# A mixture-of-experts layer: routed experts computed densely for every token, or on sorted blocks of token and expert pairs

## The diff under test

The routed experts are no longer computed for every token. After the top-4 choice each (token, expert) pair gets a slot: TensorE counts, with a triangular matrix of ones, how many earlier tokens chose the same expert, VectorE turns the counts into slots such that each block of 128 slots belongs to one expert, and 32 small matmuls of one-hot matrices write the list of token numbers, 128 x 47. 47 blocks hold the 4096 pairs in any case that can occur. For each block GpSimd issues an indirect DMA that gathers 128 token rows (256 values and the 16 routing weights) from DRAM; they are transposed by TensorE, split, multiplied by the expert's gate and up weights (352 columns), silu and product follow, the result is transposed and split again, multiplied by the down weights (256 columns), scaled by each row's weight, and added by an indirect, accumulating DMA into one of two sums in DRAM, taken in turns. An adding DMA waits for the one before it on the same sum. The expert of a block is read by TensorE from a list. All 16 experts' split weights are held in SBUF. At the end both sums are read back and added to `hid`. The shared experts stay as they were, split into their own weights. `hid + x1` is replaced by starting one sum from `x1`.

```diff
...
-NM_R = NE * EI // P
-NM = SH_TILES + NM_R
-GM = 5
-NMG = NM // GM
+RAWS = 5
 FPACK = 3 * D
+GU = 2 * EI
+EPACK = DC * GU + 2 * D
+ESLOT = 2 * EPACK
+RAW_SLOTS = 4
+NB = (T * TOPK + NE * (P - 1)) // P
+LIST = NB + NB % 2
+XROW = D + NE
+ACCS = 2
+TRASH = P
+ACC_SETS = 16 * (ACCS + 1)
+EARLY = 4
 LN_EPS, RMS_EPS = 1e-5, 1e-6
...
+        zero = space.act[:, 0:1, :]
+        sp.wait_ge(keep["made"], 4)
+        for k in range(1, ACCS):
+            sp.dma_start(keep["acc"][k].rearrange("(p a) n -> p a n", p=P), zero.to_broadcast([P, TT + 1, D])
+                         ).then_inc(keep["acc_set"], 16)
+        sp.dma_start(keep["acc"][0][T:T + TRASH, :], space.act[:, 0, :]).then_inc(keep["acc_set"], 16)
+        sp.wait_ge(hid_ready, 1)
+        sp.dma_start(keep["acc"][0][0:T, :].rearrange("(i p) n -> p i n", p=P), keep["x1"][:]
+                     ).then_inc(keep["acc_set"], 16)
+        with sp.Fori(2, NG + 1) as g:
...
+        for e in range(EARLY):
+            load(e)
+        for i in range(TT):
+            store_rows(i)
+        sp.wait_ge(routed, WEIGHTS)
+        sp.dma_start(rows_dram[:, D:XROW].rearrange("(i p) n -> p i n", p=P), wf[:]).then_inc(rows_stored, 16)
+        for e in range(EARLY, NE):
+            load(e)
+        for k in range(ACCS):
+            sp.wait_ge(added[k], 16 * ((NB - k + ACCS - 1) // ACCS))
+        for i in range(TT):
+            for k in range(ACCS):
+                sp.dma_start(space.sums[:, k, i, :], acc[k][i * P:(i + 1) * P, :]).then_inc(sum_loads[i][0], 16)
...
+        def gather(b):
+            if b >= 3:
+                pool.wait_ge(bx_turned, X_CHUNKS + b - 2)
+                pool.wait_ge(mixed, b - 2)
+            nc.gpsimd.indirect_dma_start(xg[:, b % 3, :], None, rows_dram,
+                                         bass.IndirectOffsetOnAxis(ap=space.take[:, b:b + 1], axis=0)
+                                         ).then_inc(ld_x[b % 3], 16)
+        def scatter(b):
+            pool.wait_ge(by_done, DOWNS + b + 1)
+            if b >= ACCS:
+                after_adds(pool, b - ACCS)
+            nc.gpsimd.indirect_dma_start(acc[b % ACCS], bass.IndirectOffsetOnAxis(ap=space.put[:, b:b + 1], axis=0),
+                                         yb[:, b % 4, :], None, compute_op=ALU.add).then_inc(added[b % ACCS], 16)
...
+        pool.wait_ge(routed, SLOTS)
+        for s in range(V_PAIRS, TT * TOPK):
+            nc.gpsimd.tensor_scalar(hot[:, s, :], space.row_no, row_of(s), None, ALU.is_equal).then_inc(pool_step, 1)
+            nc.gpsimd.tensor_scalar(tokens[:, s, :], space.block_no, block_of(s), token_of(s), ALU.is_equal, ALU.mult
+                                    ).then_inc(pool_step, 1)
+        low(4)
+        low(5)
+        expert_low(3)
+        pool.wait_ge(routed, TAKE)
+        pool.wait_ge(rows_stored, 16 * (TT + 1))
+        for b in range(3):
+            gather(b)
+        pool.wait_ge(bounds_ready, 2 + 2)
+        nc.gpsimd.tensor_tensor(mine[:], started[:], ended[:], ALU.subtract).then_inc(pool_step, 1)
+        for b in range(3, 5):
+            gather(b)
+        pool.wait_ge(routed, PUT)
+        pool.wait_ge(keep["acc_set"], ACC_SETS)
+        for t in range(NB + 3):
+            if t + 5 < NB:
+                gather(t + 5)
+            if t >= 3:
+                scatter(t - 3)
         for i in range(TT):
-            nc.gpsimd.tensor_tensor(hid[:, i, :], hid[:, i, :], x1[:, i, :], ALU.add).then_inc(x_added, 1)
-        rest(4, 4, slice(0, 2 * D), wh_done, w_done)
-        for k in range(GM):
-            rest(k, k, slice(2 * D, 3 * D), dh_done, d_done)
-        for k in range(GM):
-            rest(GM + k, k, slice(0, 2 * D), wh_done, w_done)
-        with pool.Fori(1, NMG) as g:
-            for k in range(GM):
-                for kd in DOWN_AT[k]:
-                    rest(g * GM + kd, kd, slice(2 * D, 3 * D), dh_done, d_done)
-                rest(g * GM + (k + GM), k, slice(0, 2 * D), wh_done, w_done)
+            pool.wait_ge(sum_loads[i][0], sum_loads[i][1] + 16 * ACCS)
+            nc.gpsimd.tensor_tensor(space.sums[:, 0, i, :], space.sums[:, 0, i, :], space.sums[:, 1, i, :], ALU.add
+                                    ).then_inc(joined, 1)
...
+        def ranks():
+            pe.wait_ge(routed, CHOSEN)
+            flat = space.chosen
+            nc.tensor.matmul(ps[:, RANK_BANK, 0:(TT + 1) * NE], space.below, flat, start=True, stop=False,
+                             skip_group_check=True)
+            for j in range(1, TT + 1):
+                mm = nc.tensor.matmul(ps[:, RANK_BANK, j * NE:(TT + 1) * NE], space.ones, flat[:, 0:(TT + 1 - j) * NE],
+                                      start=False, stop=(j == TT), skip_group_check=True)
+            mm.then_inc(rank_ready, 1)
...
+        def list_tokens():
+            for s in range(TT * TOPK):
+                if s < V_PAIRS:
+                    pe.wait_ge(hot_v, s // (2 * TOPK) + 1)
+                else:
+                    pe.wait_ge(pool_step, MARKED)
+                mm = nc.tensor.matmul(ps[:, LIST_BANK, 0:LIST], hot[:, s, :], tokens[:, s, :], start=(s == 0),
+                                      stop=(s == TT * TOPK - 1), skip_group_check=True)
+            mm.then_inc(listed, 1)
...
+        gate_up(0)
+        turn(1)
+        summed(pe, 6)
+        gate_up(1)
+        logits(1)
+        gate_up(2, turn_logits)
+        gate_up(3)
+        ranks()
+        gate_up(4)
+        gate_up(5)
+        for i in range(TT // 2):
+            down(i)
+        list_tokens()
+        for i in range(TT // 2, TT):
+            down(i)
+        def turn_rows(b):
+            pe.wait_ge(ld_x[b % 3], 16 * (b // 3 + 1))
+            if b < 2:
+                pe.wait_ge(dn_free, b + 1)
+            else:
+                pe.wait_ge(bx_low, X_CHUNKS + b - 1)
+            for c in range(DC):
+                mm = nc.tensor.transpose(ps[:, T_BANK + b % 2, c * P:(c + 1) * P], xg[:, b % 3, c * P:(c + 1) * P],
+                                         ident[:])
+            mm.then_inc(bx_turned, 1)
+        def weights_of(b):
+            place = nc.tensor.value_load(space.place[:, b:b + 1], min_val=0, max_val=NE - 1)
+            return ew[:, bass.ds(place, 1), :].rearrange("p a n -> p (a n)")
+        def gate_up_rows(b, mine):
+            if b < EARLY:
+                pe.wait_ge(el_pool, b + 1)
+            elif b < NE:
+                pe.wait_ge(el_vec, b + 1 - EARLY)
+            if b < 2:
+                pe.wait_ge(dn_free, 3 + b)
+            else:
+                pe.wait_ge(act_done, A_TILES + b - 1)
+            pe.wait_ge(bx_low, X_CHUNKS + b + 1)
+            out = ps[:, G_BANK + b % 2, 0:GU]
+            for c in range(DC):
+                high = mine[:, c * GU:(c + 1) * GU]
+                low = mine[:, EPACK + c * GU:EPACK + (c + 1) * GU]
+                mm = three_passes(nc, out, [x[:, b % 2, c, :] for x in bx], (high, low), c == 0, c == DC - 1)
+            mm.then_inc(gu_ready, 1)
+        def turn_act(b):
+            pe.wait_ge(act_done, A_TILES + b + 1)
+            if b >= 2:
+                pe.wait_ge(ba_low, b - 1)
+            elif b == 0:
+                pe.wait_ge(routed, TAKE)
+                pe.wait_ge(routed, PUT)
+            for c in range(2):
+                mm = nc.tensor.transpose(ps[:, A_BANK + b % 2, c * P:(c + 1) * P], act_rows[:, b % 2, c * P:(c + 1) * P],
+                                         ident[:])
+            mm.then_inc(ba_turned, 1)
+        def down_rows(b, mine):
+            pe.wait_ge(ba_low, b + 1)
+            if b >= 2:
+                pe.wait_ge(by_done, DOWNS + b - 1)
+            for c in range(2):
+                at = DC * GU + c * D
+                mm = three_passes(nc, ps[:, Y_BANK + b % 2, 0:D], [x[:, b % 2, c, :] for x in ba],
+                                  (mine[:, at:at + D], mine[:, EPACK + at:EPACK + at + D]), c == 0, c == 1)
+            mm.then_inc(by_ready, 1)
+        turn_rows(0)
+        turn_rows(1)
+        pe.wait_ge(routed, PLACE)
+        held = {}
+        for t in range(NB + 2):
+            if t < NB:
+                held[t] = weights_of(t)
+                gate_up_rows(t, held[t])
+            if t + 2 < NB:
+                turn_rows(t + 2)
+            if 1 <= t <= NB:
+                turn_act(t - 1)
+            if t >= 2:
+                down_rows(t - 2, held.pop(t - 2))
...
+        def high_rows(b):
+            act.wait_ge(bx_turned, X_CHUNKS + b + 1)
+            if b >= 2:
+                act.wait_ge(gu_ready, A_TILES + b - 1)
+            nc.scalar.activation(bx[0][:, b % 2, :, :].rearrange("p c n -> p (c n)"), ps[:, T_BANK + b % 2, 0:D],
+                                 ACT.Copy).then_inc(bx_high, 1)
+        def silu_rows(b):
+            act.wait_ge(gu_ready, A_TILES + b + 1)
+            if b >= 2:
+                act.wait_ge(ba_turned, b - 1)
+            nc.scalar.activation(act_rows[:, b % 2, 0:EI], ps[:, G_BANK + b % 2, 0:EI], ACT.Silu
```

(250 more changed lines are left out.)

500 lines of the change are left out of this document (198 added, 302 removed).

## What the kernel has to compute

```python
hid = hidden_states + attn_out
x2 = rmsnorm(hid, ln2_w).reshape(-1, h)
logits = x2 @ gate_w.T
probs = jax.nn.softmax(logits, axis=-1)
top_w, top_i = jax.lax.top_k(probs, TOPK)                  # TOPK = 4
top_w = top_w / jnp.sum(top_w, axis=-1, keepdims=True)
wfull = jnp.sum(jax.nn.one_hot(top_i, E) * top_w[..., None], axis=1)      # E = 16
gu = jnp.einsum('th,eih->tei', x2, w1)                     # w1: 16 x 352 x 256
g, u = (gu[..., :I], gu[..., I:])                          # I = 176
act = jax.nn.silu(g) * u
down = jnp.einsum('tei,ehi->teh', act, w2)                 # w2: 16 x 256 x 176
routed = jnp.einsum('te,teh->th', wfull, down)
sgu = x2 @ sh_gu_w.T
shared = jax.nn.silu(sgu[..., :SHI]) * sgu[..., SHI:] @ sh_down_w.T       # SHI = 352
return hid + (routed + shared)                             # then a layer norm
```

## Baseline

| | |
|---|---|
| time, median of 3 | 772.6 us (772.11 to 774.5) |
| profiled execution, span | 770.4 us |
| expert stage in it | about 545 to 770 us |
| busy over the span | TensorE 95%, VectorE 74%, ScalarE 60%, GpSimd 45% |
| 640 to 680 us (40.00 us) | PE 39.64, weight load 34.78, DVE 23.34, ACT 15.43, POOL 10.13 us busy, granted clock 1.00 |
| DMA over the span | 59.02 MB, 16 engines busy 25.0% for the main queue |

### Its profile

The page is one execution under the profiler, slowest core; times in us unless marked ns, Lnnn a source line. Parts: engine busy times, 40 slices in busy tenths (PEclk is TensorE's granted clock), DMA queues, the critical chain, the costliest instruction groups (busy, mean ns, idle before and its releaser), DMA issues.

```text
span 770.4 us, 12306 instructions
## 1 busy us (share of the span) xinstructions
PE 733.2 (95%) x4036; PEld 572.4 (74%) x4036; DVE 568.5 (74%) x1222; ACT 458.4 (60%) x1022; POOL 343.4 (45%) x305
## 2 busy tenths in 40 slices
PE   7996899999989999999999999998999999999996
PEld 3443455455546888898889989987879888888986
DVE  3689999998899678847884876677665655647376
ACT  4699869777765467727763675475753433425153
POOL 1006989999779733513432443132334222313130
PEclk9998999999999999999999999999999999999999
DMA  8022433433221200000010110000318551515101
GB/s 326 17 76 80 111 111 96 127 102 108 68 88 57 81 29 29 29 28 29 29 56 0 45 37 28 22 22 27 117 32 226 143 159 48 162 50 169 48 0 55
DMA packets 25212, 59.02 MB, mean 77 GB/s; under 512 B 3616, under 2 KB 5152, under 8 KB 25040
## 3 DMA queue, kind: packets, MB, share of 16 engines
q1 hardware_dynamic: 25024, 58.21, 25.0%
q10 hardware_dynamic: 144, 0.26, 0.1%
HBM read 57.21 MB, written 1.25 MB: 76 GB/s over the span
## 4 chain that ended last, share of the span: by engine, by line
PE 52%; issue 18%; DVE 13%; POOL 11%; ACT 5%; DMA 0%; DVEq 0%; POOLq 0%; SPq 0%; ACTq 0%
PE ps L1036 11%; PE ps L1038 10%; PE ps L1037 10%; PE ps L551 8%; POOL a_p L1163 4%; POOL m_ring L408 3%; PE ps L500 3%; DVE m_ring L905 3%; POOL a_wl L1157 3%; PE ps L456 2%; PE ps L509 2%; PE ps L1226 2%; PE ps L555 2%; DVE e_aw L2080 1%; DVE e_sg L2072 1%
## 5 line engine op out<-in xcount | busy, mean ns | idle before, releaser
L1163 POOL TENSOR_TENSOR a_p<-a_p,a_rs 128x128 f32<-128x128 f32 x124 | 58.9, 507 | 166.4 <-DVE a_rs L1494 166.4
L551 PE MATMUL ps<-m_ring,ident 128*128 128x512 f32 x256 | 120.5, 598 | 5.5 <-POOL m_ring L408 5.4
L1733 POOL TENSOR_TENSOR e_wl<-raw,e_wh 128x512 fp32r<-128x512 f32 (+1 forms) x55 | 57.4, 1053 | 150.8 <-ACT e_wh L1873 78.2
L408 POOL TENSOR_TENSOR m_ring<-m_ring,m_c_sb 128x1024 f32<-128x1024 f32 x40 | 94.3, 2365 | 15.2 <-DVE m_ring L905 13.8
L400 POOL TENSOR_TENSOR m_ring<-m_du,m_b_sb 128x1024 f32<-128x1024 f32 x31 | 73.4, 2366 | 59.9 <-DVE m_ring L892 59.9
L551 PEld LDWEIGHTS ps<-m_ring,ident 128*128 128x128 f32 x256 | 46.8, 190 | 49.7 <-issue 37.0
L1383 ACT ACTIVATE a_p<-a_p,a_nmax 128x128 f32<-128x128 f32 (+1 forms) x128 | 57.0, 447 | 37.4 <-DVE a_nmax L1487 37.1
L1036 PE MATMUL ps<-a_rowsh,e_wh 128*128 128x512 f32 x200 | 78.2, 391 | 0.0
L1037 PE MATMUL ps<-a_rowsl,e_wh 128*128 128x512 f32 x200 | 77.9, 389 | 0.0
L1038 PE MATMUL ps<-a_rowsh,e_wl 128*128 128x512 f32 x200 | 77.9, 389 | 0.0
L905 DVE TENSOR_TENSOR_SCAN m_ring<-m_first,ps 128x1024 f32<-128x1024 f32 x32 | 72.8, 2276 | 6.6 <-ACT ps L754 4.4
(11 more groups left out here) (233 smaller groups left out, 2118.1 us busy)
## 6 DMA issues: line engine op xcount, KB each, us to landing
raw<-in_expert_w SPq DMA_DIRECT2D x30, 384.0 KB, 3.4
raw<-in_attn_w SPq DMA_DIRECT2D x20, 512.0 KB, 3.3
m_c_sb<-bc SPq DMA_DIRECT2D x40, 256.0 KB, 3.5
m_b_sb<-bc SPq DMA_DIRECT2D x32, 256.0 KB, 4.1
e_wb<-wt SPq DMA_DIRECT2D x18, 256.0 KB, 4.6
e_wb<-wt SPq DMA_DIRECT2D x4, 448.0 KB, 5.7
e_wb<-wt SPq DMA_DIRECT2D x4, 384.0 KB, 4.3
x<-in_x_tok SPq DMA_DIRECT2D x1, 1024.0 KB, 9.5
```

What stands on the lines that cost most here:

```text
L408: nc.gpsimd.tensor_tensor(split(slot(n)), split(slot(n)), c_sb[:, k % C_BUFS:k % C_BUFS + 1, :].to_broadcast([P, 2, HALF]), ALU.mult).then ...
L551: nc.tensor.matmul(ps[:, Y_BANK + c, :], ident[:, :], slot(n)[:, c * HALF:(c + 1) * HALF], start=False, stop=False, skip_group_check=True) ...
L1163: nc.gpsimd.tensor_tensor(p[:, b, cols], p[:, b, cols], rs[:, b, t:t + 1].to_broadcast([P, count]), ALU.mult).then_inc(norm_done, 1)
L1733: nc.gpsimd.tensor_tensor(w[1][:, k, cols], raw[:, k, cols], w[0][:, k, cols].bitcast(F32), ALU.subtract).then_inc(low, 1)
```

## Expected

The prediction took TensorE to set the time in the expert stage. Terms: -183 + 127 + 10 + 25 + 12 = -9, with part of the list hidden -16, giving 756 us; 8 in 10 between 718 and 804.

## On the chip

New time over old: 1.0291, so slower.

The changed kernel takes 795.64 us (793.53 to 795.87) beside 772.36 us for the kernel before: a ratio of 1.0291, 95% interval 1.027 to 1.0311. It is 23 us slower. The profiled execution has a span of 791.8 us, 21.4 us more than before.

A forecast was written before the change was run, and what follows sets the result against it.

The forecast's parts named there:

- What bounds the kernel before: Expert stage before the change: TensorE sets the time, 8.32 us a tile; removing 22 routed tiles saves 183 us.
- What a block costs TensorE: Each of the 47 blocks: twelve matmuls 1.6 us plus four transposes of about 0.11 us, some 2.1 us.
- The block's period: Time per block in the routed stage, all engines and waits included: 2.7 us, 127 us for 47 blocks.
- lump of waits: Per block: expert's register read, waits between engines and issuing two indirect DMAs on GpSimd, included in the estimated 2.7 us.
- the early weights: Among the blocks: 10 us more while ScalarE and VectorE still split twelve experts' weights.
- The start: Serial routing chain before the first block: TensorE waits from near 577 until about 602 us, 25 us added.
- shared work that hides the list: Before the blocks: part of the list hidden behind shared work, moving the sum from -9 to -16 us.
- The end: After the blocks: last adding DMA, reading back two sums and adding them, about 12 us above the 10 us tail.
- The way to the slower side: Adds in the blocks: 7.4 us each on two sums, GpSimd in order; 47 us more, about 803 us; slower 0.34.

## Review

### Why the prediction was wrong

It said 756 us, 16 us faster, with a range of 718 to 804 us. The kernel took 795.6 us, 23 us slower, inside the range but on the other side. That is a miss of 37 us in the profiled spans: 12 in the blocks, 10 at the start, 14 at the end, 1.4 in what comes before.

**The main cause of the outcome: GpSimd issues two indirect DMAs for each block, and that sets the pace of the blocks.** A gather holds it 0.99 us and an adding one 1.59 us, with 0.30 us before each: 3.18 us a block, 47 times, against 2.19 us that TensorE needs. With the rows brought by plain DMAs of fixed places from SyncE's queue, so that the gather's issuing was taken from GpSimd, the kernel took 762.6 us, 33 us less, and less than the 773.5 us that the kernel before took beside it. With a plain indirect write instead of the add, 0.6 us less of GpSimd a block, it took 766.4 us (one run).

- **What bounds the kernel before: right.** The prediction said that TensorE sets the time there. It is busy 39.64 of 40 us, a tile takes 8.32 us, and the 22 routed tiles that go are 183 us.
- **What a block costs TensorE: right.** The prediction worked out 2.1 us from 12 matmuls and 4 transposes. With the rows brought from SyncE's queue and four sums instead of two, of which two were read back, a block took 2.19 us at a TensorE busy 39.97 of 40 us.
- **The block's period: the step that failed first.** It summed TensorE and ScalarE and put the two indirect DMAs into a lump of waits of 0.6 us, 2.7 us a block, 127 us in all, and 10 us for the early weights: 137 us. GpSimd was never summed as an engine with a period of its own. Measured 149 us, of which the stretch from 650 to 749 us runs at GpSimd's 3.19 us a block without a wait: the 47 gathers and 47 adds hold it 126.5 us, and with 0.30 us before each 155 us, a little of it ahead of the first block and behind the last. That this stretch missed by only 12 us is in part luck: the period alone is 0.5 us a block too small, 23 us over 47 blocks, and the 10 us allowed for the early weights covered some of it. Up to 650 us the adds come 3.75 us apart, about 4 us more in all than at 3.19. The Trainium skill, DMA: Bandwidth & Descriptors, section Anatomy of one DMA, puts most of the fixed 2.0 us of a DMA issued from GpSimd on completion and calls the generation of descriptors small and variable. The traces agree that the part on GpSimd is the smaller one: it is 0.99 us for 128 rows, or 1.59 us with an add, of the 3.2 and 3.8 us from issue to landing. But one such part follows another on GpSimd, so it is what counts here; the landing is hidden, for gathers by three row buffers.
- **The start: too small.** It expected that TensorE's blocks start some 25 us later and took 7 off for shared work that hides the list; the measured cost is 28 us. The first half of the shared down products did not fill the gap but waited itself: TensorE stood still for 17.1 us ahead of them, because the low parts of the activations, which they need, stood behind 13.2 us of one-hot marks in GpSimd's order. The second half ran while the first rows were gathered. With all marks on VectorE the first block started 6.0 us earlier and the kernel took 789.7 us instead of 795.6. A small part is the clock: behind that wait, from 594.2 to 597.1 us, and again from 604.1 to 607.4 us, the granted clock was 0.50, the lower level of 1.2 GHz, and the down matmuls started 0.21 us apart instead of 0.12, some 2.7 us in all.
- **The end: too small, and the largest of the three misses.** It put down 12 us more than before; it was 26. From the last matmul to the end took 31.9 us instead of 5.8: 10.7 us until the last add has landed, since with two sums the last eight go one pair in about 4.5 us, and 21.2 us to read both sums back, add and normalize. In the kernel before, the last down product is added straight from PSUM and most of the layer norm runs beside TensorE. Four sums brought the last nine adds from 18.1 to 14.9 us; no run took the rest apart, it is read from the traces.
- **The way to the slower side: its time near by luck, its reason wrong.** It gave 803 us for adding DMAs that take 7.4 us each on two sums. Where they alone set the pace, one follows the one before it on its sum after about 4.5 us. With four sums instead of two, of which two were read back, a block still took 3.19 us and the kernel 794.2 us (one run). The part of it that was right, both indirect DMAs through GpSimd in order, had no number of its own.

So of 183 us of TensorE time removed, 149 are spent on blocks, 28 on a start in which routing is serial and 26 on an end through DRAM. No one of the three misses accounts for the outcome alone: each is smaller than the 23 us. But the pace of the blocks is the one cost whose removal was seen to turn the result round, 119 us for the 47 blocks instead of 149.

### What to carry to other kernels

When work moves to indirect DMAs, sum the engine that issues them like any other: count of DMAs times what one holds it, with the gap before each, and compare that period with the matmuls'. Sorting tokens pays here only by what is left of it: the blocks take TensorE 2.19 us each, 103 us in all, for 183 us of dense tiles, and 54 us of serial start and end stand against that. That would leave 26 us; the kernel with rows from SyncE's queue and four sums, which leaves out the right rows and half of the routed result, took 751.0 us, 21 less than the kernel before. Where one engine has small work for two customers, put what TensorE waits for first (moving the marks away was tried here, the order alone was not).

### What the hardware showed beyond that

- An adding indirect DMA of 128 rows of 256 values holds GpSimd 1.59 us, a plain one to the same place 0.99 us, a gather of 128 rows of 272 values 0.99 us. The engine that only issues a DMA pays for the adding.
- VectorE and GpSimd hold each other up. Beside GpSimd's subtractions eight small VectorE operations took 5.30 us instead of 1.79. In the changed kernel one VectorE multiplication of 128x128, which takes 0.29 us elsewhere, took 2.47 us and ended as GpSimd's split of an expert's weights did:

```profile
573.80 2.81 POOL L1872 TENSOR_TENSOR x_w<-raw,x_w 128x1216 fp32r<-128x1216 f32 x1 [6.77 <-ACT x_w L2120]
...
574.29 2.47 DVE L2335 TENSOR_TENSOR e_slot<-e_rank,rest 128x128 f32<-128x128 f32 x1
```

  The Trainium skill, SBUF — State Buffer, section Who interferes with whom, states that a VectorE instruction with two inputs in SBUF contends with a GpSimd instruction that reads SBUF; this row agrees. GpSimd was held up as well: four of its sixteen one-hot marks took 1.35 to 1.93 us instead of 0.53 to 0.62, each beside a VectorE operation that makes eight marks or compares block bounds. That is some 4.5 of the 13.2 us that the low parts stood behind. The first of the four, beside VectorE's, and one that ran alone:

```profile
580.30 1.66 POOL L1907 TENSOR_SCALAR e_tokens<-rest,e_block 128x48 fp32r<-128x48 f32 x1
580.23 1.22 DVE L2351 TENSOR_TENSOR e_hot<-e_row,rest 128x1024 fp32r<-128x1024 f32 x1
...
582.49 0.53 POOL L1907 TENSOR_SCALAR e_tokens<-rest,e_block 128x48 fp32r<-128x48 f32 x1
```

- Where the adds set the pace, a pair on two sums took 4.5 to 4.7 us, from landings of 3.7 to 4.0 us and some 0.7 us between landing and the next issue.
